# Packed weight loads, raw first tiles and ScalarE's conversion in the start of a four-layer graph kernel

## The edit

The query and key weights and the query bias come in one load (qkb), and the weights of the values, of layer 1 and of layer 3 in another (wv_w1_b3), both joined on the host. On SyncE's queue four raw tiles go ahead of the second weight load and of x; the value bias comes after all eight. The converting load of graph 0 is gone: ScalarE converts its eight raw tiles, two after each of the first four exponentials, with the row sums, and each transpose waits for its own tile. GpSimd starts the load of graph 1 when four guards are done, not when the last raw tile has landed. TensorE runs four idle products at the start, where it ran eight, and five more between the query weights and the product that uses them. The cut parts rename the packed slices, move the helper for idle products, and take the row sums of graph 0 as plain sums.

```diff
@@ -200,16 +200,15 @@
 
         identf = sb("identf", [P, P], F32)
         ident16 = sb("ident16", [P, P], F16)
-        wq_s = sb("wq_s", [P, D], F32)
-        wk_s = sb("wk_s", [P, D], F32)
+        qkb_s = sb("qkb_s", [P, 2 * D + 1], F32)
+        wq_s, wk_s, bq_s = qkb_s[:, 0:D], qkb_s[:, D:2 * D], qkb_s[:, 2 * D:2 * D + 1]
         wqk = sb("wqk", [P, D], F32)
-        wv_s = sb("wv_s", [P, D], F32)
-        w1_s = sb("w1_s", [P, D], F32)
-        b3_s = sb("b3_s", [P, D], F32)
+        late_weights = sb("late_weights", [P, 3 * D], F32)
+        wv_s, w1_s, b3_s = [late_weights[:, n * D:(n + 1) * D] for n in range(3)]
         wext = sb("wext", [P, D + 2 * H], F32)
         bv_s = sb("bv_s", [P, D], F32)
         b1_s = sb("b1_s", [P, D], F32)
-        bqcol = sb("bqcol", [P, 2], F32)
+        bqcol = sb("bqcol", [P, 1], F32)
         powers = sb("powers", [P, T, 2], F32)
 
         rowacc = [sb(f"rowacc{p}", [P, T], F32) for p in range(2)]
...
@@ -365,19 +368,17 @@
             def on_all_partitions(row, n):
                 return row.rearrange("(a d) -> a d", a=1).broadcast_to([P, n])
 
-            load(wq_s[:, :], Wq, qk_in)
-            load(wk_s[:, :], Wk, qk_in)
-            load(bqcol[:, 0:1], bq.rearrange("(p a) -> p a", a=1), qk_in)
+            load(qkb_s[:, :], qkb, qk_in)
             for t in range(T):
                 if t == T // 2:
-                    load(bv_s[:, :], on_all_partitions(bv, D), bv_in)
+                    load(late_weights[:, :], wv_w1_b3, wv_in)
+                    load(x0[:, :, :], x_v[0], x_in)
                 load(first_adj[:, t, :], adj_v[0][:, t, :], first_in[t])
+            load(bv_s[:, :], on_all_partitions(bv, D), bv_in)
             load(wext[:, 0:D], W2, heads_in)
             load(sjbuf[:, 0:2 * D],
                  a2.rearrange("(a h) c -> a (h c)", a=1).broadcast_to([P, 2 * D]), heads_in)
-            load(w1_s[:, :], W1T, late_in)
             load(b1_s[:, :], on_all_partitions(b1, D), late_in)
-            load(b3_s[:, :], B3, late_in)
 
             def number(g):
                 return g.base
...
@@ -408,8 +409,10 @@
                 if g.base > 0:
                     sp.wait_ge(widened["agg1"], g.count(T))
                 for t in range(T):
-                    if t % 4 == 0:
-                        sp.wait_ge(adj_in[g.parity][t // 4], g.count_own(16, 16))
+                    if g.base == 0:
+                        sp.wait_ge(rowsums, t + 1)
+                    elif t % 4 == 0:
+                        sp.wait_ge(adj_in[g.parity][t // 4], adjs_loaded(g))
                     sp.dma_start_transpose(adjT[:, :, t * P:(t + 1) * P], adjs[g.parity][:, t, :]).then_inc(turned, 16)
 
             def turn_older(kind, o):
...
@@ -468,8 +471,7 @@
             pool.memset(powers[:, :, 1], -1.0).then_inc(pool_init, 1)
             pool.memset(vv[:, :, D:D + 1], 1.0).then_inc(pool_init, 1)
             pool.wait_ge(pool_init, 3)
-            pool.wait_ge(first_in[T - 1], 16)
-            load_adj(Graph(0))
+            pool.wait_ge(guarded, T // 2)
             load_adj(Graph(1))
             pool.wait_ge(bv_in, 16)
 
...
@@ -483,12 +485,12 @@
 
             def degree_of(g):
                 if g.base == 0:
-                    pool.wait_ge(rowsums, T // 2)
-                    pool.wait_ge(maskb_made, T)
+                    pool.wait_ge(rowsums, T)
                 else:
                     pool.wait_ge(maskb_made, g.count(T, T))
                 pool.nop(nofuse=True)
-                pool.tensor_scalar(neighbours[:, :], rowacc[g.parity][:, :], NEG * N, 1.0 / NEG, ALU.add, ALU.mult)\
+                offset, factor = (0.0, 1.0) if g.base == 0 else (NEG * N, 1.0 / NEG)
+                pool.tensor_scalar(neighbours[:, :], rowacc[g.parity][:, :], offset, factor, ALU.add, ALU.mult)\
                     .then_inc(degrees, 1)
                 pool.wait_ge(degrees, g.count(4, 1))
                 pool.tensor_scalar(degree[:, :], neighbours[:, :], 1.0, None, ALU.add).then_inc(degrees, 1)
...
@@ -589,26 +591,24 @@
         @block.scalar
         def _(act):
             act.dma_start(xT[:, :], xTl[0]).then_inc(xT_in, 16)
-            act.dma_start(wv_s[:, :], WvT).then_inc(wv_in, 16)
-            act.dma_start(x0[:, :, :], x_v[0]).then_inc(x_in, 16)
 
             def take_query_weights():
                 act.wait_ge(wqk_full, 1)
                 act.activation(wqk[:, :], Z[:, 0, 0:D], ACT.Copy)
-                act.activation(bqcol[:, 1:2], Z[:, 1, 0:1], ACT.Copy, scale=SCALE).then_inc(act_init, 1)
+                act.activation(bqcol[:, :], Z[:, 1, 0:1], ACT.Copy, scale=SCALE).then_inc(act_init, 1)
                 act.wait_ge(act_init, 1)
 
-            def sum_row(t):
+            def convert_first(t):
                 act.wait_ge(first_in[t], 16)
-                act.activation(steps[:, t, :], first_adj[:, t, :], ACT.Copy, bias=-NEG, scale=NEG,
+                act.activation(adjs[0][:, t, :], first_adj[:, t, :], ACT.Copy,
                                accum_out=rowacc[0][:, t:t + 1]).then_inc(rowsums, 1)
 
             def make_late_first_maskb():
                 act.wait_ge(maskb_made, T // 2)
                 for t in range(T // 2, T):
                     act.wait_ge(first_in[t], 16)
-                    act.activation(maskb[:, t, :], first_adj[:, t, :], ACT.Copy, bias=-NEG, scale=NEG,
-                                   accum_out=rowacc[0][:, t:t + 1]).then_inc(maskb_made, 1)
+                    act.activation(maskb[:, t, :], first_adj[:, t, :], ACT.Copy, bias=-NEG, scale=NEG)\
+                        .then_inc(maskb_made, 1)
 
             def take(kind, g, name, k, dst, src):
                 act.wait_ge(full[name], g.count(PER[name], k + 1))
...
@@ -724,7 +724,8 @@
                             take_group(kind, o, "sj", 0)
                         if kind == "first":
                             if n < 4:
-                                sum_row(n)
+                                convert_first(2 * n)
+                                convert_first(2 * n + 1)
                             elif n < 7:
                                 make_maskb(Graph(1), [n - 4])
                         if kind == "full":
...
@@ -1147,11 +1148,18 @@
         def _(pe):
             pe.wait_ge(ident_made, 2)
 
+            def idle_products(bank, n):
+
+                four = ident16[:, :].unsqueeze(1).broadcast_to([P, 4, P])
+                for _ in range(n):
+                    pe.matmul(bank.rearrange("p (a c) -> p a c", a=4), ident16[:, :], four, start=True, stop=True)
+
             def query_weights():
 
-                pe.wait_ge(qk_in, 48)
-                pe.matmul(Z[:, 0, 0:D], wq_s[:, :], wk_s[:, :], start=True, stop=True)
-                pe.matmul(Z[:, 1, 0:1], wk_s[:, :], bqcol[:, 0:1], start=True, stop=True).then_inc(wqk_full, 1)
+                pe.wait_ge(qk_in, 16)
+                pe.matmul(Z[:, 0, 0:D], wq_s, wk_s, start=True, stop=True)
+                pe.matmul(Z[:, 1, 0:1], wk_s, bq_s, start=True, stop=True).then_inc(wqk_full, 1)
+                idle_products(slot("s", Graph(0), 0)[:, 0, :], 5)
                 pe.wait_ge(act_init, 1)
 
             def claim(name, g, k):
...
@@ -1396,10 +1399,7 @@
                 following = Graph(g.base + 1)
                 if kind == "first":
                     pe.wait_ge(dve_init, 1)
-                    warming = ident16[:, :].unsqueeze(1).broadcast_to([P, 4, P])
-                    for _ in range(8):
-                        pe.matmul(slot("s", g, 0)[:, 0, :].rearrange("p (a c) -> p a c", a=4), ident16[:, :], warming,
-                                  start=True, stop=True)
+                    idle_products(slot("s", g, 0)[:, 0, :], 4)
                     for name in ("q", "v"):
                         project(kind, g, name)
                     for t in range(5):
...
@@ -1442,8 +1442,6 @@
                     mask_sums(kind, g, 1)
                     for h in range(1 if kind == "last" else 0, H):
                         head_sums(kind, g, h)
-                if kind == "first":
-                    pe.wait_ge(late_in, 48)
                 if kind != "last":
                     layer1(kind, g)
                 if kind == "first":
...
```

More of the change, by code:

```diff
@@ L72, in count_own, with gnn_kernel @@
         return (self.base // 2) * per + k
-def gnn_kernel(nc, x, xTl, adj, Wq, bq, Wk, WvT, bv, W1T, b1, W2, a2, B3, out):
+def gnn_kernel(nc, x, xTl, adj, qkb, wv_w1_b3, bv, b1, W2, a2, out):
     NB, N, D = x.shape
@@ L339, in wide, with adjs_loaded @@
             return wide_low[:, t, :] if t < T // 2 else wide_high[:, t - T // 2, :]
+        def adjs_loaded(g):
+            return g.count_own(16, 16) if g.parity else g.count_own(16, 0)
         def uses_until(agg, g, t):
@@ L625, in make_maskb @@
                     if t % 4 == 0:
-                        act.wait_ge(adj_in[g.parity][t // 4], g.count_own(16, 16))
+                        act.wait_ge(adj_in[g.parity][t // 4], adjs_loaded(g))
```

(24 more changed lines are left out.)

## What the kernel has to compute

```python
def _L0_gnn_ref(hidden_states, attention_mask, Wq, bq, Wk, Wv, bv):
    q = hidden_states @ Wq.T + bq
    k = hidden_states @ Wk.T
    v = hidden_states @ Wv.T + bv
    scores = jnp.einsum('bhqd,bhkd->bhqk', q * SCALE, k)
    scores = scores + (1.0 - attention_mask)[:, None, :, :] * NEG
    probs = jax.nn.softmax(scores, axis=-1)
    return jnp.einsum('bhqk,bhkd->bhqd', probs, v)
...
x = _layernorm(x + _L0_gnn_ref(x, adj, ...))
x = _layernorm(x + _L1_gnn_ref(x, adj, L1_gnn_W, L1_gnn_b))
x = _layernorm(x + _L2_gnn_ref(x, adj, L2_gnn_W, L2_gnn_a))
x = _layernorm(x + _L3_gnn_ref(x, adj, L3_gnn_B))
```

## Baseline

| | before |
|---|---|
| time, median of 3 runs | 868.18 us (868.04 to 869.5) |
| the profiled execution's own time | 868.1 us |
| its span | 865.7 us |
| busy: PE, DVE, ACT, POOL | 94%, 81%, 71%, 34% |
| chain that ended last: PE, DVE, issue, ACT | 78%, 13%, 4%, 3% |
| q0 (GpSimd's loads) | 16.78 MB, 11.1% of the 16 DMA engines |

### Its profile

One profiled execution on the slowest core, in us unless ns is written; L12 is line 12 of the kernel. 1 busy time (PEld: TensorE's weight loads), 2 busy tenths in 40 slices (PEclk: granted clock), 3 DMA queues, 4 the chain that ended last, 5 costly groups with the idle time before them and its releaser, 6 DMA issues.

```text
span 865.7 us, 25417 instructions
## 1 busy us (share of the span) xinstructions
PE 812.0 (94%) x10861; PEld 675.4 (78%) x10876; DVE 701.6 (81%) x1639; ACT 613.6 (71%) x732; POOL 298.2 (34%) x311
## 2 busy tenths in 40 slices
PE   7797999989999899999999899998999899997795
PEld 3575689867998579976898579985799678984794
DVE  4537777988979798897979889797978979796985
ACT  3365585886859777697868878597767977686862
POOL 1114332326413362234323264133622253224602
PEclk9899999999999999999999999999999999999798
DMA  7985125581385615592264914866145922660110
GB/s 273 186 146 107 50 74 86 78 159 50 123 102 102 143 28 116 82 170 75 99 100 72 151 49 123 101 118 127 41 106 79 179 66 74 89 111 26 50 28 24
DMA packets 168768, 85.79 MB, mean 99 GB/s; under 512 B 136880, under 2 KB 154416, under 8 KB 168656
## 3 DMA queue, kind: packets, MB, share of 16 engines
q1 hardware_dynamic: 158880, 66.28, 38.7%
q0 software_dynamic: 8448, 16.78, 11.1%
q10 hardware_dynamic: 1328, 1.11, 0.4%
HBM read 63.05 MB, written 4.33 MB: 78 GB/s over the span
## 4 chain that ended last, share of the span: by engine, by line
PE 78%; DVE 13%; issue 4%; ACT 3%; DMA 1%; POOL 1%; POOLq 0%; SPq 0%; DVEq 0%; ACTq 0%
PE ring L1328 19%; PE Z L1292 13%; PE ring L1258 13%; PE ring L1305 11%; PE Z L1345 11%; PE ring L1252 3%; DVE ring L817 2%; PE ring L1361 2%; PE ring L1177 2%; PE ring L1193 1%; DVE maskb L809 1%; ACT steps L684 1%; DVE cmat L870 1%; DVE x L995 1%; DVE meanvar L891 1%
## 5 line engine op out<-in xcount | busy, mean ns | idle before, releaser
L684 ACT ACTIVATE steps<-sjrow,steepsi 128x1024 bf16<-128x1024 f32 x256 | 274.7, 1137 | 107.8 <-DVE cmat L870 70.2
L870 DVE TENSOR_TENSOR cmat<-steps,adj 128x1024 f16<-128x1024 bf16 x184 | 151.3, 865 | 53.2 <-ACT steps L684 29.7
L1292 PEld LDWEIGHTS Z<-vv,probs 128*128 128x128 f32 x1024 | 123.1, 192 | 21.4 <-issue 17.2
L1328 PE MATMUL ring<-vparts,cmat 128*128 128x66 bf16 x4224 | 134.5, 193 | 0.0
L1328 PEld LDWEIGHTS ring<-vparts,cmat 128*128 128x128 f16 x4224 | 133.1, 97 | 0.2 <-issue 0.2
L1258 PE MATMUL ring<-qT,xT 128*128 128x512 f32 x256 | 125.1, 611 | 0.6 <-DVE smax L817 0.6
L1292 PE MATMUL Z<-vv,probs 128*128 128x129 f32 x1024 | 123.4, 275 | 0.0
L504 POOL TENSOR_SCALAR vareps<-meanvar 128x4 f32<-128x4 f32 x64 | 14.8, 231 | 270.5 <-DVE meanvar L891 270.5
L700 ACT ACTIVATE probs<-ring 128x1024 f32<-128x1024 f32 x64 | 65.3, 1020 | 53.5 <-PE ring L1258 46.5
L1305 PE MATMUL ring<-vparts,adj 128*128 128x132 bf16 x1536 | 94.0, 222 | 0.0
L1305 PEld LDWEIGHTS ring<-vparts,adj 128*128 128x128 f16 x1536 | 93.3, 96 | 0.1
(11 more groups left out here) (134 smaller groups left out, 1308.5 us busy)
## 6 DMA issues: line engine op xcount, KB each, us to landing
adj<-in_adj_dram POOLq DMA_DIRECT2D x16, 1024.0 KB, 12.9
sjrow<-sj_rows SPq DMA_DIRECT2D x31, 512.0 KB, 4.1
cmat<-in_adj_dram SPq DMA_DIRECT2D x8, 512.0 KB, 10.4
out_dram<-x SPq DMA_DIRECT2D x16, 256.0 KB, 2.4
xT<-in_xT_dram SPq DMA_DIRECT2D x7, 512.0 KB, 4.9
x<-in_x_dram SPq DMA_DIRECT2D x7, 512.0 KB, 4.2
adjT<-adj SPq DMA_TRANSPOSE x64, 3.6
cmat<-adj SPq DMA_TRANSPOSE x56, 4.5
```

Of the source, the lines that this page charges most:

```text
L684: act.activation(steps[:, n % STEPS, :], sjrow[:, h % 2, :], ACT.Relu, bias=steepsi[:, t, h:h + 1], scale=STEEP).then_inc(step_made, 1)
L870: dve.tensor_tensor(c_of[:, t, :], steps[:, n % STEPS, :], adjs[o.parity][:, t, :], ALU.min)\
L1292: last = pe.matmul(zq[:, q, 0:D + 1], probs[:, n % 2, j, q * P:(q + 1) * P], vv[:, kt, :], start=kt == 0 and q % 2 == 0, stop=kt == T - 1, ...
L1328: last = pe.matmul(s[:, jt, 0:VW], c_of[:, t, jt * P:(jt + 1) * P], vparts[:, t, h, part, :], start=t == 0 and part == 0, stop=t == T - 1 ...
```

## Expected

The prediction took TensorE to set the time nearly alone (78% of the chain of waits) after the first 35 us. Savings of 4.0 + 1.5 + 0.7, about 6.2 us, gave 862.0 us, between 859.0 and 864.8.

## Timing with the edit

The edit saved 0.87% of the run time.

| | before | after |
|---|---|---|
| time, median of 4 runs | 868.84 us (868.04 to 869.91) | 861.33 us (860.17 to 861.54) |
| ratio | | 0.9913, 95% interval [0.9899, 0.9928] |
| the profiled execution's own time | 868.1 us | 861.54 us |
| its span | 865.7 us | 859.7 us |

The kernel became 7.5 us faster. The lines of the timeline that answer to the earlier trace rows: the four guards are done before GpSimd issues anything, and the fourth follows the third at once.

What follows compares the result with a forecast made beforehand.

Steps and rivals of the forecast that it cites:

- The stall: First step: VectorE's guard subtractions held beside GpSimd's load issues and bias addition; starting GpSimd after four guards saves 4.0 us.
- the fourth guard's subtraction: First step, VectorE: of two guard subtractions taking 4.85 us together, the second goes on just after GpSimd's addition.
- The clock: TensorE after standing still in the first step: came back at 1.2 GHz; without that, most slow products go, saving 1.5 us.
- The start: Kernel start: packed load and raw tiles ahead of x should help 2 us; idle products and later value weights leave 0.7.
- the saved time reaches the end almost undiminished: Time saved in one core's first 35 us comes ahead of work TensorE sets nearly alone, so almost all should count.
- ScalarE's conversions fit in: First step: two conversions per tile in four tiles, some 3.2 us with the exponential, fit inside TensorE's 4.0 us.
- the transposes are done long before they are widened: First graph: transposes start later, tile by tile, but finish long before widening; no cost counted.

## Afterwards

### Why the time fell by 7.5 us, and where the prediction missed

The main cause is a pair: the first scores no longer wait for a stalled guard, and the transposes of the first graph no longer wait for a converted load. In the traces the first is worth 6.0 us, 4.0 of stall (26.71 - 15.33 = 11.38 us from the first approximate scores to the first guarded mask, 7.40 after the change) and 2.0 of half clock behind it. Most of it reaches the end only with the second. With GpSimd's late start alone in the old kernel, which puts off the converted load too, the stall was gone and the time was 868.75 us, ratio 1.0002 [0.9985, 1.0019]. With only GpSimd's bias addition put off it was 866.46 us. With the late start and ScalarE's conversion it was 863.38 us, ratio 0.9938 [0.9913, 0.9963]. The packed loads and the idle products are the rest of the way to 861.33, but the interval of the whole change, [0.9899, 0.9928], overlaps the last one, so this part is not clear of noise. The conversion without the late start, on the old loads, was not run.

The prediction was 862.0 us (859.0 to 864.8) and the time 861.33. Its sum was 4.0 + 1.5 + 0.7 = 6.2 us, taken to reach the end almost whole. Point by point:

- The stall, put at 4.0 us: right, 3.98 in the traces. That GpSimd causes it was right, and the experiments say with which instruction. With only the bias addition moved behind the guards, the third and fourth subtraction took 0.93 us together in the midst of GpSimd's load issues, and there was no stall. With GpSimd's early start put back into the changed kernel, the stall was back and the time was 865.49 us. The prediction took the fourth guard's subtraction for the held one; the trace of the old kernel has it as the third's, 4.46 us where 0.48 is usual, and the fourth follows it at 26.18:

```profile
21.80 4.46 DVE L809 TENSOR_SCALAR maskb<-maskb,guard 128x1024 f16<-128x1024 f16 x1
```

  In three executions a subtraction of f16 tiles beside the addition ended 0.3 us behind it: at 26.26 with the addition over at 25.96 in the old kernel, at 22.98 with it over at 22.69 in the changed kernel with the early start, at 31.24 with it over at 30.95 in the old kernel with the late start. The Trainium skill, "SBUF — State Buffer", section "Who interferes with whom", says that VectorE in its two-port modes and GpSimd exclude each other for a whole instruction. These ends agree with it in the main, though 0.3 us is less than the 0.48 us that a subtraction takes alone, and no run here shows in which mode it ran; the starts are taken up below. The f32 row maxima beside the addition took 1.23 us each, as they do elsewhere.
- The clock, put at 1.5 us: right in kind, 2.0 measured (lead 6.85 at the first mask, 8.87 at the first product with the values). In the old kernel TensorE came back from its wait at 1.2 GHz (granted clock 0.50 from 26 to 30 us); in the new one it stood at 1.00, 2.4 GHz, from 12 to 28 us.
- The start, put at 0.7 us: this term was mis-sized, it measured 2.87 us. The prediction feared that the five idle products ahead of the query product and the later value weights would take most of the gain. The value weights did set the start, but they landed at 10.41, while in the old kernel the value product began at 12.27. The idle products cost nothing because TensorE waits for those weights anyway: without them the kernel took 861.34 us.
- That the saved time reaches the end almost undiminished: this step failed in the profiled executions. Of 8.9 us at the first product with the values, 6.0 were left at the end. The lead fell by 2.0 us over pauses of TensorE in later sums of heads, and by 0.9 us in the last step, where the same stretch of half clock covered more dense products. By the medians 7.5 us came through. The four runs differ by 1.4 us, and pauses stand in the profiles of the experiments too, so how much they take on average, and whether the change has a part in them, is open. The start was worth 2.2 us more than was counted, and 2.9 us of the lead were lost later: that the total came so close is in part luck.
- That ScalarE's conversions fit in and that the transposes are done long before they are widened: right for the changed kernel, where widening began at 49.29 without waiting. But the prediction treated the conversion as harmless, and it is what lets the gain through. In the old kernel the last transpose was issued at 52.38 and took 3.9 us to land, so at about 56.3, against widening from 58.17: 1.9 us of slack behind a stall and half clock of 6 us in all. The trace of the old kernel has both lines (the issue by SyncE's queue; its time to landing):

```profile
52.38 1.72 SPq L413 DMA_TRANSPOSE adjT<-adj  x1
...
adjT<-adj SPq DMA_TRANSPOSE x1, 3.9
```

  With only the bias addition put off, the last transpose landed at 57.05 and the time fell by 2.1 us. With the late start, which also moved the converted load from 20.28 to 25.31, it landed at 60.48, later than the old kernel had begun to widen, and nothing was gained.

The packed loads alone, with GpSimd's and ScalarE's parts put back, took 863.87 us. The shares are therefore not additive: 0 us for the late start, 4.6 for the loads, 5.1 for start and conversion together, 7.5 for all. Part of what the loads alone gain is the stall again: it was gone in their profile (7.48 us from the scores to the masks), with the guards further ahead of the addition.

What stays open: why the third subtraction in the old kernel, begun at 21.80, was not over at 22.28, when GpSimd's addition is recorded only from 23.59. By the recorded starts it was first, and yet it was held. Issuing alone caused no stall with the addition put off or with the packed loads alone; spans on GpSimd are rough in this profile, and no run tells whether the addition held VectorE before its recorded start.

### What to carry to other kernels

Before crediting the removal of a wait, look for the work that ends next behind it: here the transposes had 1.9 us of slack, and a wait that also put off their load by 5 us removed 6 us of stall and half clock and gained nothing. A VectorE operation on f16 tiles that suddenly takes nine times its usual time (4.46 us for 0.48) calls for a look at what GpSimd does until it ends; a later start of one GpSimd addition was enough to remove the stall. Time the parts of a bundled change apart and together, as each part may only pay with another.

### What was unexpected in the hardware

A load of 0.5 KB took longer than each of the two 64 KB loads issued just ahead of it, and was less steady: the query bias, 128 pieces of 4 bytes, took 4.6, 5.6, 6.2 and 7.7 us from issue to landing in four profiles, the two weight loads 3.3 to 4.6 us. Packed with 128 KB of weights into one load it took 3.5 us, and 3.7 to 3.9 us in the other kernels that pack it.
